# A graph layer on one core: POOL subtracts means four tiles at a time, ScalarE takes the maximum, own rows are stored by partition

### What does this kernel compute?

```python
# x: (12500, 128); src, dst: 200000 edges, dst sorted; W: (128, 256); b: (128,)
h = maximum(layernorm(x), 0)
degs = segment_sum(1, dst);  norm = maximum(degs, 1) ** -0.5
msg = concat([h[dst], h[src]]) @ W.T + b
msg = (norm[src] * norm[dst])[:, None] * msg
out = x + segment_sum(msg, dst)
```

### What was edited?

POOL subtracts the means of a whole unit in one instruction with a broadcast operand and no longer takes the maximum; ScalarE's copy of the turned unit becomes a Relu. The last pass of POOL's rows is moved ahead of the lists. Own rows are stored with one run of memory for each partition and read back a tile at a time from there. The last two passes of the table are stored unit by unit, and the last two passes of own rows after them. The clearing of `A` is divided: the second half waits for its own stores only, and stands later in VectorE's program.

```diff
+    STORES = [(FIRST_UNIT[i], FIRST_UNIT[i + 1]) for i in range(PASSES - 2)]
+    STORES += [(u, u + 1) for u in range(FIRST_UNIT[PASSES - 2], NU)]
...
-    own_rows = nc.dram_tensor("own_rows", (TILES * P, D), f32, kind="Internal").ap()
+    own_rows = nc.dram_tensor("own_rows", (P, TILES * D), f32, kind="Internal").ap()
...
+        A0_STORED = sum(1 for i in range(PASSES) if CUTS[i] * D < AW)
...
             def store_own(i):
                 sp.wait_ge(transformed_out, HALVES_TO[FIRST_UNIT[i + 1]])
-                sp.dma_start(row_of(own_rows, CUTS[i], CUTS[i + 1] - CUTS[i]), zall[:, CUTS[i]:CUTS[i + 1], :]).then_inc(own_stored, 16)
+                sp.dma_start(own_rows[:, CUTS[i] * D:CUTS[i + 1] * D], EX[:, CUTS[i] * D:CUTS[i + 1] * D]).then_inc(
+                    own_front if i < A0_STORED else own_back, 16)
...
+                u0, u9 = STORES[i]
+                t0, t9 = UNITS[u0][0], sum(UNITS[u9 - 1])
+                sp.wait_ge(h_low, u9)
+                sp.dma_start(row_of(table3, t0, t9 - t0), H3[:, t0:t9, :]).then_inc(table_done, 16)
+
+            for i in range(PASSES - 2):
+                store_own(i)
+                if i >= 2:
+                    store_table(i - 2)
+            for i in range(PASSES - 4, len(STORES)):
+                store_table(i)
+            for i in range(PASSES - 2, PASSES):
+                store_own(i)
...
-                    sp.dma_start(z_st[t % 3][0:r, :], own_rows[t * P:t * P + r, :]).then_inc(xz_loaded[t % 3], 16)
+                    sp.dma_start(z_st[t % 3][0:r, :], own_rows[0:r, t * D:(t + 1) * D]).then_inc(xz_loaded[t % 3], 16)
...
-                    for k in range(t, t + n):
-                        last = U.tensor_scalar(xall[:, k, :], xall[:, k, :], mean[:, k:k + 1], 0.0, ALU.subtract, ALU.max)
-                    last.then_inc(rows_ready, 1)
+                    U.tensor_tensor(xall[:, t:t + n, :], xall[:, t:t + n, :], mean[:, t:t + n].unsqueeze(2).broadcast_to([P, n, D]),
+                                    ALU.subtract).then_inc(rows_ready, 1)
...
             variances(2)
             means(6)
+            centred_rows(6)
             variances(3)
...
-            unscaled_rows(6)
...
-                A_.copy(rT[u % 2][:, 0:n * D], TURNED[u % 2][:, 0:n * D]).then_inc(turned_out, 1)
+                A_.activation(rT[u % 2][:, 0:n * D], TURNED[u % 2][:, 0:n * D], ACT.Relu).then_inc(turned_out, 1)
...
-                dve.wait_ge(own_stored, 16 * PASSES)
                 dve.wait_ge(lists_done, 1)
-                for i in range(2):
+
+                def clear_edge(i):
+
+                    if i == 0:
+                        dve.wait_ge(own_front, 16 * A0_STORED)
+                    else:
+                        dve.wait_ge(own_back, 16 * (PASSES - A0_STORED))
                     V.memset(A[i][:, :, CLEAR:P], 0.0).then_inc(a_clear, 1)
+
+                clear_edge(0)
...
+                        if r == 0 and j == 6:
+                            clear_edge(1)
```

More of the change, by code:

```diff
@@ L365, in gnn_layer @@
         h_low = sem("h_low")
-        own_stored = sem("own_stored")
+        own_front = sem("own_front")
+        own_back = sem("own_back")
         table_done = sem("table_done")
@@ L483, in store_own @@
                 sp.wait_ge(transformed_out, HALVES_TO[FIRST_UNIT[i + 1]])
-                sp.dma_start(row_of(own_rows, CUTS[i], CUTS[i + 1] - CUTS[i]), zall[:, CUTS[i]:CUTS[i + 1], :]).then_inc(own_stored, 16)
+                sp.dma_start(own_rows[:, CUTS[i] * D:CUTS[i + 1] * D], EX[:, CUTS[i] * D:CUTS[i + 1] * D]).then_inc(
+                    own_front if i < A0_STORED else own_back, 16)
             def store_table(i):
[L487 to L503, removed]
+                u0, u9 = STORES[i]
[10 more added lines that the diff above has]
+                store_own(i)
             quick = flag_value(sp)
             with sp.If(quick == 1):
-                sp.wait_ge(own_stored, 16 * PASSES)
+                sp.wait_ge(own_front, 16 * A0_STORED)
+                sp.wait_ge(own_back, 16 * (PASSES - A0_STORED))
                 def load_xz(t):
@@ L525, in _ @@
             with sp.Else():
-                sp.wait_ge(table_done, 16 * PASSES)
-                sp.wait_ge(own_stored, 16 * PASSES)
+                sp.wait_ge(table_done, 16 * len(STORES))
+                sp.wait_ge(own_front, 16 * A0_STORED)
+                sp.wait_ge(own_back, 16 * (PASSES - A0_STORED))
                 sp.wait_ge(bb_in, 16)
@@ L591, in means, with centred_rows @@
                 link(U.tensor_single_scalar(mean[:, s], mean[:, s], 0.5, ALU.mult))
-            def unscaled_rows(i):
+            def centred_rows(i):
                 for u in range(FIRST_UNIT[i], FIRST_UNIT[i + 1]):
                     t, n = UNITS[u]
-                    for k in range(t, t + n):
-                        last = U.tensor_scalar(xall[:, k, :], xall[:, k, :], mean[:, k:k + 1], 0.0, ALU.subtract, ALU.max)
-                    last.then_inc(rows_ready, 1)
+                    U.tensor_tensor(xall[:, t:t + n, :], xall[:, t:t + n, :], mean[:, t:t + n].unsqueeze(2).broadcast_to([P, n, D]),
+                                    ALU.subtract).then_inc(rows_ready, 1)
             def variances(g):
@@ L611, in _ @@
                 means(i)
-                unscaled_rows(i)
+                centred_rows(i)
             variances(0)
@@ L617, in _ @@
             means(2)
-            unscaled_rows(2)
+            centred_rows(2)
             pool.wait_ge(base_ready, 1)
@@ L632, in _ @@
             means(3)
-            unscaled_rows(3)
+            centred_rows(3)
             variances(1)
@@ L667, in _ @@
             U.tensor_scalar(RBp, RBp, place[:, 0:1], None, ALU.add).then_inc(lists_done, 1)
-            unscaled_rows(6)
             quick = flag_value(pool)
-            pool.wait_ge(table_done, 16 * PASSES)
+            pool.wait_ge(table_done, 16 * len(STORES))
             with pool.If(quick == 1):
```

### Where does the old version spend its time?

The page is one execution under the profiler, slowest core; times in us unless marked ns, Lnnn a source line. Parts: engine busy times, 40 slices in busy tenths (PEclk is TensorE's granted clock), DMA queues, the critical chain, the costliest instruction groups (busy, mean ns, idle before and its releaser), DMA issues.

```text
span 1579.4 us, 27819 instructions
## 1 busy us (share of the span) xinstructions
PE 1394.0 (88%) x8258; PEld 808.7 (51%) x8258; DVE 905.5 (57%) x1957; ACT 859.4 (54%) x1726; POOL 1195.0 (76%) x1251
## 2 busy tenths in 40 slices
PE   6735479999999999999999999999999999999996
PEld 5524235555555555555555555555555555555553
DVE  7956646555556555555655565646555645565542
ACT  4427466555555655556565555555555565555640
POOL 7997277777777777777777777777777777777775
PEclk8867889999999999999999999999999999999998
DMA  8122923333333333333333333333333333333332
GB/s 209 46 56 67 252 70 94 87 94 88 90 89 98 87 93 92 92 93 90 89 97 87 92 89 96 87 92 88 95 90 91 91 90 92 94 93 92 92 87 74
DMA packets 131063, 149.43 MB, mean 95 GB/s; under 512 B 21868, under 2 KB 113964, under 8 KB 130718
## 3 DMA queue, kind: packets, MB, share of 16 engines
q0 software_dynamic: 50256, 104.06, 26.0%
q1 hardware_dynamic: 80656, 43.57, 10.4%
HBM read 124.99 MB, written 22.56 MB: 93 GB/s over the span
## 4 chain that ended last, share of the span: by engine, by line
PE 42%; POOL 30%; issue 12%; DMA 7%; DVE 6%; ACT 2%; ACTq 0%; SPq 0%; POOLq 0%; DVEq 0%
POOL XE L680 22%; PE bank L1417 22%; PE bank L1408 10%; PE bank L1397 6%; DMA XE<-table,srci 5%; POOL XE L598 5%; PE bank L1428 3%; DVE XE L1174 2%; DVE XE L1169 1%; DVE XE L1168 1%; DVE XE L1154 1%; DMA table<-HB 1%; ACT XE L841 1%; DVE XE L1170 1%; PE bank L1280 1%
## 5 line engine op out<-in xcount | busy, mean ns | idle before, releaser
L680 POOL DMA_INDIRECT XE<-table,srci x1047 | 1050.5, 1003 | 351.1 <-issue 293.2
L841 ACT CAST XE<-bank 128x462 f32 (+1 forms) x1548 | 769.0, 579 | 583.4 <-PE bank L1408 579.8
L1417 PE MATMUL bank<-HB,XE 128*128 128x387 bf16 x4214 | 862.3, 327 | 1.0 <-ACT XE L841 1.0
L1417 PEld LDWEIGHTS bank<-HB,XE 128*128 128x128 bf16 x4214 | 409.6, 97 | 286.2 <-ACT XE L841 1.3
L1154 DVE TENSOR_SCALAR XE<-XE,rel 128x1372 bf16<-128x1372 f16 x516 | 302.5, 593 | 275.7 <-PE bank L1408 273.3
L1408 PE MATMUL bank<-XE 128*128 128x462 bf16 (+1 forms) x1548 | 397.2, 358 | 23.7 <-DVE XE L1154 20.3
L1397 PE MATMUL bank<-XE 128*128 128x387 bf16 x1047 | 342.4, 327 | 74.1 <-DMA XE<-table,srci 36.3
L1408 PEld LDWEIGHTS bank<-XE 128*128 128x128 bf16 x1548 | 144.5, 97 | 168.9 <-DVE XE L1154 37.2
L1168 DVE COPY XE<-bank 128x129 f32<-128x129 f32 x131 | 37.8, 288 | 293.9 <-PE bank L1397 283.6
L1397 PEld LDWEIGHTS bank<-XE 128*128 128x128 bf16 x1047 | 101.2, 97 | 195.1 <-issue 84.1
L1139 DVE TENSOR_TENSOR XE<-bank,rel 128x1536 bf16<-128x1536 f32 x88 | 152.6, 1734 | 0.0
(11 more groups left out here) (155 smaller groups left out, 452.3 us busy)
## 6 DMA issues: line engine op xcount, KB each, us to landing
XE<-table,srci POOLq DMA_INDIRECT x1047
table<-HB SPq DMA_DIRECT2D x5, 1358.0 KB, 10.3
XE<-in_x SPq DMA_DIRECT2D x97, 64.0 KB
XE<-own_rows SPq DMA_DIRECT2D x97, 64.0 KB
out_nodes<-XE SPq DMA_DIRECT2D x97, 64.0 KB, 1.7
XE<-in_x SPq DMA_DIRECT2D x6, 896.0 KB, 11.1
own_rows<-XE SPq DMA_DIRECT2D x5, 896.0 KB, 4.7
table<-HB SPq DMA_DIRECT2D x1, 1455.0 KB, 14.6
```

The lines of the kernel that those rows point to most:

```text
L680: pool.indirect_dma_start(G[:, n % SLOTS, :], None, table3[:, :], bass.IndirectOffsetOnAxis(ap=srci[:, c0 + j:c0 + j + 1], axis=0)).then_i ...
L841: A_.copy(A[s % 2][:, h0:h1, bass.ds(column, W14)], BUILD[i][:, 0:(h1 - h0) * W14].rearrange("p (h w) -> p h w", w=W14)).then_inc(counts_m ...
L1417: last = T.matmul(DENSE[s % 2][:, 0:3 * (D + 1)], A[s % 2][:, h, :], H3[:, h, 0:3 * (D + 1)], start=(h == 0), stop=(h == HI - 1), skip_gro ...
```

### How long did it take before?

| what | before |
|---|---|
| median of 3 runs | 1576.02 us (1575.46 to 1580.11) |
| the profiled execution's own time | 1581.23 us |
| its span in the trace | 1579.4 us |
| TensorE busy | 1394.0 us (88%) |
| POOL busy | 1195.0 us (76%) |
| VectorE busy | 905.5 us (57%) |
| ScalarE busy | 859.4 us (54%) |
| mean granted TensorE clock | 0.968 |

### Faster or slower?

The edit saved 1.7% of the run time.

| what | before | after |
|---|---|---|
| median | 1576.33 us (1575.46 to 1580.11, 4 runs) | 1550.11 us (1547.69 to 1552.35, 4 runs) |
| ratio, 95% interval | | 0.9829 (0.9807 to 0.9851) |
| span in the trace | 1579.4 us | 1547.7 us |
| POOL busy | 1195.0 us | 1140.3 us |
| VectorE busy | 905.5 us | 915.5 us |

The kernel became 26.2 us faster; 33 us were forecast. The two profiled executions lie 31.7 us apart. The first matmul of the second stage that uses gathered rows came 29.1 us earlier (202.12 to 173.03 us); the 1377.3 us from there to the end of the span became 1374.7 us.

The account below looks back on a forecast made before the run. POOL was taken to pace the prologue, with the kernel afterwards near TensorE's and POOL's limits, left alone by the change. The terms summed as 1576 - 31 - 2 = 1543 us, range 1530 to 1560, chance of faster 0.93.

Parts of the forecast that it names:

- POOL paces the prologue and loses about 50 us of work: Prologue, before the first gather at 199 us: POOL's 89.1 us of subtract-and-maximum become 31 to 45 us.
- The forecast of 1.1 to 1.6 us for a unit of four tiles: POOL's new 512-element instruction in the prologue, judged from a 516-element broadcast subtraction of 1130 ns; 28 units take 31 to 45 us.
- The maximum costs nothing in ScalarE's copy: Prologue: the maximum rides in a copy that ScalarE makes anyway, at no cost.
- VectorE's idle time of 34 us, which waits behind POOL, is the most that comes out ahead of the last unit; I put the last low part 31 us earlier: Prologue: VectorE's own work cannot shrink, so idle time bounds the gain; last low part from 182.9 to near 152 us.
- three waits that I counted: VectorE's prologue idle stretches of 7.6, 20.8 and 5.4 us, for a ScalarE copy said to lie behind POOL's tiles.
- The lists that POOL makes for the second stage move forward by about the same: POOL's lists, ended at 149.9 us before, move forward about as much; a few microseconds of a new wait stay.
- Behind the last low part only 2 us are gained, because VectorE's clearing, lists and first counts fill the time anyway: Prologue's end: the last table store, 14.6 us before, lands sooner, but VectorE's work fills about the same time; 2 us gained.
- The strongest other way, reading own rows back from a strided layout holds up the finishing: Finishing: each of 98 tiles read back waits 0.5 us, 49 us return, kernel takes 1592 us; chance of slower 0.03.
- the sum of 31 + 2 = 33 us: Whole gain forecast: 31 us up to the last low part and 2 us behind it, from 1576 to 1543 us.

### Why was the prediction right in direction and range, and which steps missed?

The main cause of the measured 26.2 us is POOL's four-tile subtraction: with it and the maximum in ScalarE's copy alone, stores as before, the kernel became 20.3 us faster (1557.26 against 1577.51 us), and the last low part of the table (VectorE's last piece of it) ended at 161.57 us as with the whole change (161.54 us; 182.86 us before). That kernel also had the last pass of POOL's rows ahead of the lists, which was not run by itself; from the lists to the last low part it took 33.0 us before and 32.8 us with it, so little can come from that. The changed stores alone gave 7.8 us (1569.68 us).

- "POOL paces the prologue and loses about 50 us of work": right. 26 of the 28 units took 26.1 us instead of 89.1 us for all tiles, and POOL's busy time up to the last low part fell from 144.4 to 92.5 us. The forecast of 1.1 to 1.6 us for a unit of four tiles stands against a measured 1104 ns. The Trainium skill, "GPSIMD Engine Reference", section "Elementwise — side-by-side cycle accounting", gives 4497 ns for a tensor_tensor addition of 2048 fp32 elements; a quarter of that, 1124 ns, is an estimate from that page with which the trace's 1104 ns agrees.
- "The maximum costs nothing in ScalarE's copy": right; 599 ns instead of 589 ns, 0.2 us for 21 full units.
- "VectorE's idle time of 34 us, which waits behind POOL, is the most that comes out ahead of the last unit; I put the last low part 31 us earlier": this term was mis-sized; it measured 21.3 us. Idle time did come out, 29.3 us of 53.0 us in all, 28.4 us of it the waits of 7.57 and 20.80 us. But the step took VectorE's own instructions as fixed, and the same 385 instructions took 137.9 us instead of 130.0 us, because POOL's rows now run while VectorE is busy. With POOL's rows left out of the last three passes they took 128.6 us, and the last low part ended at 152.03 us, 9.5 us earlier. The Trainium skill, "GPSIMD Engine Reference", section "Key points", says that GpSimd shares its SBUF interfaces with VectorE and contends with its instructions that run in a two-port mode or have two SBUF inputs. The trace agrees as far as it goes: among the instructions that grew is a subtraction of two SBUF tensors (0.68 to 1.53 us). Bf16 comparisons grew too (28 of them from 4.93 to 8.55 us); no run shows in which mode they run.
- One of the three waits that I counted, 5.36 us, was not behind POOL's rows at all. It stayed, with 5.30 us, because ScalarE does its check of the edge lists there (109.1 to 115.0 us). With the check three units earlier the wait vanished, the lists ended 7.7 us sooner and the last low part 5.0 us sooner (kernel 1542.92 us).
- "The lists that POOL makes for the second stage move forward by about the same": right as a relation; they moved by 21.2 us (149.9 to 128.75 us), and the last units followed them by 32.8 us, before by 33.0 us.
- "Behind the last low part only 2 us are gained, because VectorE's clearing, lists and first counts fill the time anyway": mis-sized; it measured 7.8 us (19.3 to 11.5 us to the first gathered matmul; 16.8 us with the old stores and the new rows). TensorE's program begins the second stage with a gathered group, so the table store and the gather came last, not VectorE. VectorE takes over only at 11.1 us, as the kernel with the new stores and the old rows shows, so up to 8.2 us were to be had. The shorter tail comes neither from the layout of the own rows (put back alone: first gather 7.3 us after the last low part, against 8.0 us) nor from storing unit by unit (put back alone: 8.6 us); what remains is the order, own rows behind the table, which was not run by itself. With the own rows behind, and the table in whole passes, the next to last table store was asked for at 153.43 us instead of 158.59 us with the old stores and the new rows.
- "The strongest other way, reading own rows back from a strided layout holds up the finishing": did not happen; from the first gathered matmul to the end the kernel took 1374.7 us, 1377.3 us before, and with the own rows back in the old layout 1373.0 us.

So the sum of 31 + 2 = 33 us was wrong in both terms and in opposite ways: 21.3 + 7.8 = 29.1 us in the trace, 26.2 us in the medians. That the sum came so near is in part luck: one term was 9.7 us too large and the other 5.8 us too small. The runs fix the prologue's part; the few microseconds between the two numbers lie in the second stage, whose length varied by up to 10 us between the profiled executions without an order that any of the changes explains.

### What carries over to other kernels?

Idle time that waits for another engine is only the gross gain; the work that then moves into the other engine's busy time can make its instructions longer, so compare busy time of the same instructions over the whole stage and not only the idle time. Ahead of a stage that starts with a gather, look at the program order of the queue that stores: a store that nobody needs soon should not stand ahead of one that the gather waits for. Where a wait is to vanish, look at what the releasing engine did just before: here the same ScalarE copy ended all three waits that I counted, but one of them stood behind a check that the change did not touch. And look at single instructions where a group grew: its total can hide one that stood still.

### What did the runs show of the hardware that was not expected?

POOL and VectorE held each other up a whole instruction at a time. POOL's chain of 11 additions of 43 elements took 4.53 us in the kernel before, at 95 us, and 15.27 us in the kernel after, at 70 us. POOL's timeline of the kernel after, first the two chains of additions, then what ran from 75 to 76 us:

```profile
59.12 6.01 POOL L641 TENSOR_TENSOR XE<-XE 128x43 f32<-128x43 f32 x12
...
69.57 15.27 POOL L650 TENSOR_TENSOR XE<-XE 128x43 f32<-128x43 f32 x11
```

```profile
71.02 11.54 POOL L650 TENSOR_TENSOR XE<-XE 128x43 f32<-128x43 f32 x1
```

So one addition took 11.54 us, and the other ten 0.28 to 0.39 us each. VectorE meanwhile worked without a break, at its usual lengths (a 512-element subtraction 0.67 us at 81.5 us). The addition ended at 82.56 us, just after the last of VectorE's subtractions of two SBUF tensors (82.41 us). In the kernel before, one of POOL's 98 tiles took 9.61 us, from 66.60 to 76.21 us, where the median tile took 0.72 us; VectorE worked without a break from 66.55 to 75.63 us. The traces of all eight kernels have one such instruction, of 9.6 us with the old rows and of 11.5 us with the new ones. That VectorE is what held it is read from these times; no run took VectorE's work away.

The other way round, a comparison of VectorE beside one of POOL's large rows took as long as the row, as the timeline of the kernel after from 91.7 to 91.8 us shows:

```profile
91.48 1.04 POOL L600 TENSOR_TENSOR XE<-XE,mean 128x512 f32<-128x512 f32 x1
...
91.52 1.08 DVE L932 TENSOR_SCALAR HB<-HB 128x224 bf16<-128x224 bf16 x1
```

The comparison right before it took 0.22 us. What decides which of the two engines waits was not tried. The single last store of 1455 KB also varied with what was queued around it: 14.6 us before, 12.7 us with the new rows and the old stores, and 7.6 us with the own rows behind it.
